# A graph network's read-back stage: the one-hot of three slots as three operations of 128 columns instead of one of 384

## The chip, the cores and the metric

The kernel runs on one core of a Trainium2 chip. A core has five engines that run their own instruction streams and meet only at semaphores: TensorE (matmul), VectorE, ScalarE, GpSimd and SyncE, beside 16 DMA engines. The metric is the device time of one execution in microseconds (us), from which the median of several runs is taken.

## The reference

Two graph layers over 6250 nodes with 128 features and 100000 edges, each followed by a residual and a layer norm. Everything is fp32. The edges come sorted by `dst`.

```python
# layer 0: messages over the edges, maximum over the edges of a dst node
h = x @ W1 + b1
e = concatenate([h[dst], h[src] - h[dst]], axis=-1)
m = relu(relu(e @ W2 + b2) @ W3 + b3)
x = layernorm(x + relu(segment_max(m, dst, num_segments=6250)))
# layer 1: weighted rows of the dst nodes, summed over the edges of a src node
msgs = edge_weight[:, None] * x[dst]
AX = segment_sum(msgs, src, num_segments=6250)
out = layernorm(x + AX @ WL.T + bL)
```

The sum of layer 1 goes to `src`, by which the edges are not sorted. The change lies in that sum.

## The kernel before

The nodes stand in 49 blocks of 128, a node on a partition. The edges stand in 784 tiles of 128.

The program has four stages. The first prepares tables. The second computes layer 0's messages, four tiles at a time, and takes the running maximum. The third, for layer 1, gathers the rows of the `dst` nodes by one-hot matmuls, multiplies them by the edge weights and packs them by block of `src` nodes: a chunk of 256 edges is permuted (L1314) into 128 "fat" rows, and each fat row has three slots (`SL = 3`) of 129 numbers (`KW`): 128 features and, as the last one, the key of the node to which they belong. The fat rows go to the table `tab` in DRAM by an indirect DMA, so that all rows of a block stand together.

The fourth is the read-back, the stage of the change. `tab` is read as 392 tiles of 128 fat rows. As a tile may span several blocks, the work is a list of 440 pairs (tile, block) (`NPAIR`). For each pair:

1. SyncE and ScalarE in turn issue one DMA of 200 KB into one of ten buffers `loaded` (L516 to L521, L699 to L704), as soon as the matmuls of the pair ten before are done.
2. VectorE (`pair_hot`, L1043 to L1050) builds the one-hots of the three slots in one of five buffers `node_hot`: element n of slot q is 1 where `n + key_off == key`. `key_off` has one column per pair, the same number on all partitions, which moves the block's nodes onto the keys; the key is a column of `loaded` that differs by partition and slot.
3. TensorE (`pair_sum`, L1336 to L1342) multiplies each slot's one-hot with its 128 features and sums the three in one of five PSUM banks. A matmul of fp32 is shown as two, so a pair has six MATMUL and six LDWEIGHTS.
4. VectorE (`pair_add`, L1051 to L1055) adds the bank to the block's 128 columns of the accumulator, whose position it has read into a register.

VectorE's order is written out: one-hot of pair r + 2, then addition of pair r. The loop (`pairs`) has 20 pairs a turn. At the start of each turn VectorE loads the 20 column positions into registers (L1058, TENSOR_LOAD) and at its end it branches (L1070). The first and the last turn stand outside the loop in plain code. After the last pair the second layer norm follows (statistics on VectorE, L937 to L948, the scaling on ScalarE, L723) and the result is stored.

In the profile, node_hot, loaded and the accumulator all carry the name `whole`, since they are parts of one large tensor, and key_off is a part of `scratch`.

Of the kernel before, what the change touches and what calls it, by code (L numbers as in the profile page):

```python
# [5 lines left out]
P = 128  # L6
D = 128
# [27 lines left out]
SL = 3  # L35
# [5 lines left out]
KW = D + 1  # L41
# [3 lines left out]
PU = 20  # L45
PL = 10
PS = 5
# [10 lines left out]
ALU = mybir.AluOpType  # L58
# [8 lines left out]
def gnn_kernel(nc, x, src, dst, edge_weight, W1, b1, W2, b2, W3, b3, WL, bL, out):  # L67
    ds = bass.ds
    IOA = bass.IndirectOffsetOnAxis
    with ExitStack() as ctx:  # L70
        def sb(name, shape, dt=F32):
            return ctx.enter_context(nc.sbuf_tensor(name, shape, dt))
# [29 lines left out]
        iota_f = sb("iota_f", [P, P])  # L102
# [95 lines left out]
        key_off = scratch  # L198
# [9 lines left out]
        loaded = l1(2 * GT * 132, PL * RW).rearrange("p (r w) -> p r w", w=RW)  # L208
        perm = l1(HX * D, 2 * GT * SLOTS).rearrange("p (s t e) -> p s t e", s=2, t=GT)
        fat = l1(HX * D + 2 * GT * SLOTS, RR * RW).rearrange("p (r w) -> p r w", w=RW)  # L210
        node_hot = l1(HX * D, PS * SL * P).rearrange("p (r q n) -> p r q n", q=SL, n=P)
# [84 lines left out]
        node_hot_done, sum_ps, sum_done, out_done, out_st = map(sem, ("node_hot_done", "sum_ps", "sum_done", "out_done", "out_st"))  # L296
# [3 lines left out]
        def grp(i, r, n=UN):  # L300
            return n * i + r
# [8 lines left out]
        def old(i, r, n=UN):  # L310

            return not isinstance(i, int) or n * i + r >= 0
# [414 lines left out]
        def _(dve):  # L727
# [8 lines left out]
            V = nc.vector  # L736
# [251 lines left out]
            for c, cols in enumerate(norm_cols):  # L988
                dve.wait_ge(seg_ld[c], 16 * NORM[c])
                for h in range(cols.start, cols.stop):  # L990
                    last = V.scalar_tensor_tensor(x1[:, h, :], rows[:, h, :], full[:, h:h + 1], x_sb[:, h, :], ALU.mult, ALU.add)
# [5 lines left out]
                for h in range(cols.start, cols.stop):  # L997
                    last = V.tensor_scalar(x1[:, h, :], x1[:, h, :], rstd[:, h:h + 1], shift_by[:, h:h + 1], ALU.mult, ALU.add)
# [44 lines left out]
            def pair_hot(i, r):  # L1043
                dve.wait_ge(pair_ld[r % PL], PAIRS0[r % PL] + 16 * (PU // PL * i + r // PL + 1))
                if old(i, r - PS, PU):
                    dve.wait_ge(sum_ps, grp(i, r - PS, PU) + 1)
                V.scalar_tensor_tensor(node_hot[:, r % PS, :, :], iota_f[:, :].unsqueeze(1).to_broadcast([P, SL, P]), key_off[:, ds(grp(i, r, PU), 1)],  # L1047
                                       loaded[:, r % PL, 0:SL * KW].rearrange("p (q w) -> p q w", w=KW)[:, :, D:KW].to_broadcast([P, SL, P]),
                                       ALU.add, ALU.is_equal).then_inc(node_hot_done, 1)

            def pair_add(i, r, at):  # L1051
                dve.wait_ge(sum_ps, grp(i, r, PU) + 1)
# [4 lines left out]
            def pairs(i):  # L1057
                _, at = nc.values_load_multi_w_load_instructions(  # L1058
                    acc_at[0:1, ds(PU * i, PU)], engines=bass.OrderedEngineSet([mybir.EngineType.DVE]), min_val=0, max_val=(NBK - 1) * D,
                    skip_runtime_bounds_check_because="a pair's block of nodes is one of the 49")  # L1060
                for r in range(PU):
                    if not isinstance(i, int) or PU * i + r + 2 < NPAIR:
                        pair_hot(i, r + 2)
                    pair_add(i, r, at[r])

            dve.wait_ge(fat_ps, K)
            for r in range(2):
                pair_hot(0, r)
# [303 lines left out]
```

## Time and profile before

| | us |
|---|---|
| median of 3 runs (2445.63 to 2449.2) | 2447.39 |
| the profiled execution's own time | 2444.32 |
| its span, from first to last instruction | 2442.5 |
| TensorE busy (matmul) | 2088.0 |
| VectorE busy | 1571.2 |
| GpSimd busy | 1271.5 |
| ScalarE busy | 926.3 |
| mean granted TensorE clock | 0.964 of full speed |

The stages in the span: tables to about 120 us, layer 0 to about 1100, the first norm and the node products to about 1200, layer 1's packing to 2047, the read-back from 2049 to 2412, the second norm to the end. Busy times are sums over all of them, so what a change in one stage is worth has to be read in that stage. The durations that the profile shows for VectorE's operations overlap: an operation starts before the one ahead of it is shown as ended. Where the pace is wanted, the distance from start to start has to be taken.

### The profile page before, as it was taken

The page shows a single profiled execution, that of the slowest core. Times are in us where ns is not written, and L with a number is a line of the kernel's source. Part 1 is how long each engine was busy: PE and PEld are TensorE (multiplying, and loading weights), DVE is VectorE, ACT ScalarE, POOL GpSimd, SP SyncE. Part 2 cuts the span into 40 slices and gives each one's busy share as a digit, 9 for nine tenths or more (in the row PEclk, how much of TensorE's full clock was granted, in tenths as well). Part 3 has the DMA queues.
Part 4 walks back from the last instruction along what each step waited for, and adds up shares of the span by engine and source line. Part 5 has one row for each costly group of instructions (what it writes and reads, how often), then busy time and mean ns, then how long its engine had stood idle before and what let it go on. Part 6 is the DMA issues. An engine that isn't in the chain of part 4 may idle for free.

```text
span 2442.5 us, 65559 instructions
## 1 busy us (share of the span) xinstructions
PE 2088.0 (85%) x16726; PEld 1885.5 (77%) x16726; DVE 1571.2 (64%) x4270; ACT 926.3 (38%) x2581; POOL 1271.5 (52%) x1307
## 2 busy tenths in 40 slices
PE   7699877878888887762799999999999998998894
PEld 7587666666666666642699999999999998888894
DVE  6487666666666666677355555555555555898897
ACT  3444333333333333332255555555555552000003
POOL 6777777777777777758244444444444442000000
PEclk9799999999999999986799999999999999999997
DMA  5577766666666666641455555555555555888885
GB/s 145 162 208 209 192 183 182 182 182 184 182 181 181 182 184 182 182 123 44 119 172 173 171 171 173 171 173 170 172 172 171 173 170 185 254 250 250 250 255 159
DMA packets 533166, 441.02 MB, mean 181 GB/s; under 512 B 63527, under 2 KB 498179, under 8 KB 533036
## 3 DMA queue, kind: packets, MB, share of 16 engines
q1 hardware_dynamic: 445072, 252.92, 37.3%
q0 software_dynamic: 53312, 138.17, 18.4%
q10 hardware_dynamic: 34652, 48.67, 6.7%
q14 instruction: 106, 0.87, 0.1%
q8 instruction: 24, 0.39, 0.1%
HBM read 294.01 MB, written 145.49 MB: 180 GB/s over the span
## 4 chain that ended last, share of the span: by engine, by line
PE 51%; POOL 31%; issue 12%; DVE 2%; DMA 2%; DVEq 1%; ACT 1%; ACTq 0%; SPq 0%; POOLq 0%
POOL whole L384 27%; PE z_ps L1314 12%; PE t_ps L1314 11%; PE m_ps L1293 7%; PE z_ps L1341 5%; PE s_ps L1302 4%; PE m_ps L1341 4%; PE t_ps L1341 3%; POOL whole L390 2%; DVEq L1058 1%; POOL m L373 1%; DMA whole<-q_tab,src_ti 1%; PE m_ps L1223 1%; ACT whole L723 1%; PE m_ps L1224 1%
## 5 line engine op out<-in xcount | busy, mean ns | idle before, releaser
L384 POOL DMA_INDIRECT whole<-q_tab,src_ti x784 | 752.8, 960 | 239.1 <-issue 234.8
L406 POOL DMA_INDIRECT tab<-whole,row_at x392 | 397.0, 1013 | 478.5 <-ACT whole L677 360.5
L1022 DVE TENSOR_SCALAR whole<-iota_n,late 128x384 f32<-128x384 f32 x784 | 292.6, 435 | 410.2 <-PE z_ps L1314 208.1
L1223 PE MATMUL m_ps<-ident,whole 128*128 128x128 f32 x1568 | 321.2, 287 | 177.7 <-DMA whole<-q_tab,src_ti 161.6
L1223 PEld LDWEIGHTS m_ps<-ident,whole 128*128 128x128 f32 x1568 | 239.8, 193 | 214.7 <-DMA whole<-q_tab,src_ti 128.6
L1224 PE MATMUL m_ps<-oh,win 128*128 128x128 f32 x1568 | 306.2, 277 | 0.0
L1047 DVE SCALAR_TENSOR_TENSOR whole<-iota_f,scratch,whole 128x384 f32<-128x384 f32 x440 | 273.1, 621 | 48.5 <-PE m_ps L1341 34.8
L610 ACT ACTIVATE m<-m_ps,bias 128x512 f32<-128x512 f32 x196 | 134.7, 687 | 426.3 <-PE m_ps L1224 423.8
L1314 PE MATMUL z_ps<-whole 128*128 128x129 f32 x2352 | 291.0, 281 | 0.0
L1314 PE MATMUL t_ps<-whole 128*128 128x129 f32 x2352 | 288.6, 279 | 0.0
L1314 PEld LDWEIGHTS z_ps<-whole 128*128 128x128 f32 x2352 | 272.3, 193 | 1.5
L1314 PEld LDWEIGHTS t_ps<-whole 128*128 128x128 f32 x2352 | 269.9, 192 | 1.5
L664 ACT ACTIVATE whole<-m_ps,late 128x128 f32<-128x128 f32 x784 | 223.5, 368 | 111.7 <-PE m_ps L1293 111.7
L907 DVE TENSOR_TENSOR_SCAN run<-row_bc,run,z_ps 128x512 f32<-128x512 uint8 x195 | 247.7, 1270 | 2.7 <-ACT z_ps L615 2.4
L1224 PEld LDWEIGHTS m_ps<-oh,win 128*128 128x128 f32 x1568 | 240.8, 194 | 0.0
L894 DVE TENSOR_TENSOR scratch<-s_ps,blk_oh 128x196 f32<-128x196 f32 x196 | 70.9, 362 | 263.1 <-PE s_ps L1210 257.6
L1293 PE MATMUL m_ps<-win,oh 128*128 128x128 f32 x1568 | 209.0, 277 | 7.5 <-DMA win<-xw_tab 7.5
L1236 PE MATMUL z_ps<-m,w 128*128 128x512 f32 x392 | 213.7, 627 | 0.0
L1293 PEld LDWEIGHTS m_ps<-win,oh 128*128 128x128 f32 x1568 | 192.5, 193 | 7.7 <-issue 7.7
L615 ACT ACTIVATE z_ps<-z_ps,bias 128x512 f32<-128x512 f32 x196 | 129.8, 662 | 170.2 <-PE z_ps L1236 169.3
L1245 PEld LDWEIGHTS t_ps<-ident,run 128*128 128x128 f32 x784 | 97.7, 141 | 108.4 <-issue 101.2
L1341 PE MATMUL z_ps<-whole 128*128 128x128 f32 x1056 | 143.9, 286 | 32.4 <-DVE whole L1047 32.4
(248 smaller groups left out, 3178.2 us busy)
## 6 DMA issues: line engine op xcount, KB each, us to landing
win<-p_tab SPq DMA_DIRECT2D x784, 64.0 KB
seg_tab<-run_e SPq DMA_DIRECT2D x196, 256.0 KB
win<-xw_tab SPq DMA_DIRECT2D x784, 64.0 KB
whole<-tab ACTq DMA_DIRECT2D x220, 200.0 KB
whole<-tab SPq DMA_DIRECT2D x220, 200.0 KB
row_bc<-seg_row_tab SPq DMA_DIRECT2D x196, 128.0 KB
whole<-q_tab,src_ti POOLq DMA_INDIRECT x784
row_bc<-seg_row_tab SPq DMA_DIRECT2D x196, 64.0 KB
```

The lines of the kernel that those rows point to most:

```text
L384: pool.indirect_dma_start(qg[:, g % RING, j, :], None, q_tab[:, :], IOA(ap=src_ti[:, t:t + 1], axis=0)).then_inc(q_ld[g % RING], 16)
L406: pool.indirect_dma_start(tab[:, :], IOA(ap=row_at[0:FR, k:k + 1], axis=0), fat[0:FR, k % RR, :], None).then_inc(fat_st[k % RR], 16)
L664: nc.scalar.activation(mt[:, s, j, 0:D], m1_ps[:, s, j * D:(j + 1) * D], ACT.Copy, scale=w_t[:, ds(GT * grp(i, r) + j, 1)])
L907: V.tensor_tensor_scan(run[:, s, :], row_bc[:, r % RB, GE:2 * GE], z_ps[:, s, :], first, ALU.mult, ALU.max).then_inc(run_done, 1)
L1022: last = V.tensor_scalar(perm[:, s, j, :], iota_n[:, 0:SLOTS], slot_t[:, ds(GT * grp(i, r) + j, 1)], None, ALU.is_equal)
L1047: V.scalar_tensor_tensor(node_hot[:, r % PS, :, :], iota_f[:, :].unsqueeze(1).to_broadcast([P, SL, P]), key_off[:, ds(grp(i, r, PU), 1)], ...
L1223: mm(m1_ps[:, s, c], lhsT=qg[:, r % RING, j, :], rhs=ident[:], start=True, stop=False)
L1224: last = mm(m1_ps[:, s, c], lhsT=win[:, r % UN, j, :], rhs=oh[:, s, c], start=False, stop=True)
L1236: mm(z_ps[:, s, :], lhsT=w3[:], rhs=m1[:, s, :], start=True, stop=True).then_inc(z_done, 1)
L1293: last = mm(m1_ps[:, s, c], lhsT=oh[:, s, c], rhs=win[:, r % UN, j, :], start=True, stop=True)
L1314: last = mm(fat_bank[s][0:FR, c, q * KW:(q + 1) * KW], lhsT=perm[:, s, CK * c + j, q * FR:(q + 1) * FR], rhs=mt[:, s, CK * c + j, 0:KW], s ...
L1341: last = mm(sum_bank[r % PS], lhsT=node_hot[:, r % PS, q, :], rhs=loaded[:, r % PL, q * KW:q * KW + D], start=q == 0, stop=q == SL - 1)
```

## The change

`pair_hot` no longer issues one `scalar_tensor_tensor` over three slots (128 partitions x 384 elements, the key read as a second tensor that repeats each key 128 times) but three `tensor_scalar`, one per slot, of 128 x 128 elements. Each has two per-partition scalars: the pair's column of `key_off` and the slot's key. The arithmetic is the same: add, then compare for equality. The waits in front and the one signal behind the last of them stay.

```diff
                     dve.wait_ge(sum_ps, grp(i, r - PS, PU) + 1)
-                V.scalar_tensor_tensor(node_hot[:, r % PS, :, :], iota_f[:, :].unsqueeze(1).to_broadcast([P, SL, P]), key_off[:, ds(grp(i, r, PU), 1)],
-                                       loaded[:, r % PL, 0:SL * KW].rearrange("p (q w) -> p q w", w=KW)[:, :, D:KW].to_broadcast([P, SL, P]),
-                                       ALU.add, ALU.is_equal).then_inc(node_hot_done, 1)
+                for q in range(SL):
+                    last = V.tensor_scalar(node_hot[:, r % PS, q, :], iota_f[:, :], key_off[:, ds(grp(i, r, PU), 1)],
+                                           loaded[:, r % PL, q * KW + D:q * KW + D + 1], ALU.add, ALU.is_equal)
+                last.then_inc(node_hot_done, 1)
```

VectorE's instructions at the start of a turn of the loop, before. `acc_at` holds the column positions, `m_ps` is one of the PSUM banks, `row_ld2` counts the loads of a buffer of `loaded`, `sum_ps` the finished matmuls of pairs, and ISA and REGISTER_ALU set registers or wait:

```order
L1058 TENSOR_LOAD acc_at
L1044 ISA
L1046 REGISTER_ALU [waits row_ld2]
L1047 ISA [waits sum_ps]
L1047 SCALAR_TENSOR_TENSOR whole<-iota_f,scratch,whole 128x384
L1052 REGISTER_ALU
L1055 ISA [waits sum_done,sum_ps]
L1055 TENSOR_TENSOR whole<-whole,m_ps 128x128
```

The same place after the change:

```order
L1059 TENSOR_LOAD acc_at
L1044 ISA
L1046 REGISTER_ALU [waits row_ld2]
L1048 ISA [waits sum_ps]
L1048 TENSOR_SCALAR whole<-iota_f,scratch,whole 128x128 x3
L1053 REGISTER_ALU
L1056 ISA [waits sum_done,sum_ps]
L1056 TENSOR_TENSOR whole<-whole,m_ps 128x128
```

Three operations stand where one stood. The register instructions and the waits are the same in number and place; the address of the pair's `key_off` column is computed once for the three.

VectorE at the end of a turn, from the last one-hot to the branch, before and then after:

```order
L1047 ISA [waits sum_ps,row_ld1]
L1047 SCALAR_TENSOR_TENSOR whole<-iota_f,scratch,whole 128x384
L1055 ISA [waits sum_done,sum_ps]
L1055 TENSOR_TENSOR whole<-whole,t_ps 128x128
L1070 REGISTER_ALU
L1070 COMPARE_AND_BRANCH
```

```order
L1048 ISA [waits sum_ps,row_ld1]
L1048 TENSOR_SCALAR whole<-iota_f,scratch,whole 128x128 x3
L1056 ISA [waits sum_done,sum_ps]
L1056 TENSOR_TENSOR whole<-whole,t_ps 128x128
L1071 REGISTER_ALU
L1071 COMPARE_AND_BRANCH
```

Here too only the operation itself is another; nothing stands at another place of the order. No other engine's order is changed.

## Rows read from the trace of the kernel before

**Rows 1.** The page's costly groups: the edited operation (busy, mean ns; idle before it).
```profile
L1047 DVE SCALAR_TENSOR_TENSOR whole<-iota_f,scratch,whole 128x384 f32<-128x384 f32 x440 | 273.1, 621 | 48.5 <-PE m_ps L1341 34.8
```
**Rows 2.** Busy times by window: PE, PEld, DVE, ACT, POOL, clock, DMA share, GB/s.
```profile
2049.00:2412.00 363.00, 326.13 (x2640) 320.73 (x2640) 322.27 (x879) 0.00 (x0) 0.00 (x0) 0.99 0.83 249
...
400.00:600.00 200.00, 159.76 (x1267) 126.43 (x1268) 132.12 (x313) 74.31 (x158) 151.72 (x159) 1.00 0.68 184
...
1100.00:1180.00 80.00, 27.55 (x122) 25.79 (x123) 55.65 (x228) 15.94 (x57) 55.28 (x46) 0.59 0.14 36
```
**Rows 3.** Waits, 2100 to 2442 us: total, times, longest.
```profile
DVE whole L1047 <- PE m_ps L1341: 31.6, 19, 1.7
PE z_ps L1341 <- DVE whole L1047: 29.5, 19, 1.6
```
**Rows 4.** Timeline of VectorE, read-back stage: start us, duration us, instruction.
```profile
2088.38 0.62 DVE L1047 SCALAR_TENSOR_TENSOR whole<-iota_f,scratch,whole 128x384 f32<-128x384 f32 x1 [1.74 <-PE m_ps L1341]
...
2100.72 0.63 DVE L1047 SCALAR_TENSOR_TENSOR whole<-iota_f,scratch,whole 128x384 f32<-128x384 f32 x1
...
2410.14 0.30 DVE L1055 TENSOR_TENSOR whole<-whole,m_ps 128x128 f32 x1
2410.34 0.63 DVE L1047 SCALAR_TENSOR_TENSOR whole<-iota_f,scratch,whole 128x384 f32<-128x384 f32 x1
2410.87 0.30 DVE L1055 TENSOR_TENSOR whole<-whole,z_ps 128x128 f32 x1
```
**Rows 5.** Timeline, TensorE's weight loads: six of a pair, and a single one.
```profile
2085.04 0.74 PEld L1341 LDWEIGHTS t_ps<-whole 128*128 128x128 f32 x6
...
2199.91 0.19 PEld L1341 LDWEIGHTS t_ps<-whole 128*128 128x128 f32 x1
```
**Rows 6.** Between two turns: last addition, load of positions (min/median/max ns), two turns' first one-hots.
```profile
2086.36 0.28 DVE L1055 TENSOR_TENSOR whole<-whole,t_ps 128x128 f32 x1
...
L1058 DVEq TENSOR_LOAD <-acc_at x22: 1349/1355/1611, 2052.8 to 2396.5; - x22
...
2186.32 0.62 DVE L1047 SCALAR_TENSOR_TENSOR whole<-iota_f,scratch,whole 128x384 f32<-128x384 f32 x1 [1.70 <-PE m_ps L1341]
...
2202.66 0.62 DVE L1047 SCALAR_TENSOR_TENSOR whole<-iota_f,scratch,whole 128x384 f32<-128x384 f32 x1 [1.70 <-PE m_ps L1341]
```
**Rows 7.** L998 and L991: durations ns (min/median/max), and eight in a row.
```profile
L998 DVE TENSOR_SCALAR whole<-whole,rstd,shift_by x49: 339/344/453, 1109.0 to 1170.3; 128x128 f32<-128x128 f32 x49
...
L991 DVE SCALAR_TENSOR_TENSOR whole<-whole,full x49: 325/347/352, 1103.7 to 1165.9; 128x128 f32<-128x128 f32 x49
...
1117.24 2.14 DVE L998 TENSOR_SCALAR whole<-whole,rstd,shift_by 128x128 f32<-128x128 f32 x8
...
1122.04 2.19 DVE L991 SCALAR_TENSOR_TENSOR whole<-whole,full 128x128 f32<-128x128 f32 x8 [2.66 <-DMA whole<-seg_tab,end_i]
```
**Rows 8.** Timeline, tensor_scalar of 128 elements with one scalar, sixteen and eight.
```profile
72.27 3.26 DVE L838 TENSOR_SCALAR win<-iota_f,in_col 128x128 f32<-128x128 f32 x16
75.45 1.67 DVE L838 TENSOR_SCALAR oh<-iota_f,in_col 128x128 f32<-128x128 f32 x8
```
**Rows 9.** tensor_scalar of 384 elements with one scalar: durations ns, and four in a row.
```profile
L1022 DVE TENSOR_SCALAR whole<-iota_n,late x784: 399/415/626, 1189.8 to 2039.3; 128x384 f32<-128x384 f32 x196
...
1500.53 1.41 DVE L1022 TENSOR_SCALAR whole<-iota_n,late 128x384 f32<-128x384 f32 x4 [2.17 <-PE z_ps L1314]
```
**Rows 10.** Timeline, two small operations of VectorE behind one another.
```profile
70.36 0.19 DVE L825 TENSOR_TENSOR full<-s_ps,start 128x28 f32<-128x28 f32 x1 [2.53 <-PE s_ps L1154]
70.46 0.18 DVE L826 TENSOR_SCALAR end_i<-s_ps 128x28 int32<-128x28 f32 x1
```
**Rows 11.** Timeline, start of the read-back stage (idle before, and its releaser, in brackets).
```profile
2053.40 2.90 PE L1341 MATMUL m_ps<-whole 128*128 128x128 f32 x12 [8.46 <-DVE whole L1047]
2054.50 0.62 DVE L1047 SCALAR_TENSOR_TENSOR whole<-iota_f,scratch,whole 128x384 f32<-128x384 f32 x1 [0.72 <-DMA whole<-tab]
...
2056.45 0.29 DVE L1055 TENSOR_TENSOR whole<-whole,m_ps 128x128 f32 x1 [0.46 <-PE m_ps L1341]
...
2057.71 0.29 DVE L1055 TENSOR_TENSOR whole<-whole,z_ps 128x128 f32 x1 [0.45 <-PE z_ps L1341]
```

## The prediction

> **What bounds the kernel now.** I read the page's table of costly groups first. The edited line, L1047, is one operation of VectorE on 128x384 elements, issued 440 times; each is shown with 621 ns, and 273 us are busy in it, 11% of the span [rows 1]. It lies only in the read-back stage, from 2049 us, when the first tiles of rows are asked for, to 2412 us, where the second layer norm begins. The busy-time table by windows shows which engines work there: TensorE and VectorE alone, GpSimd and ScalarE at zero, the DMA engines 83% busy, TensorE's granted clock 0.99 [rows 2]. So one of three things sets the pace: VectorE, TensorE or the transfers.
>
> The table of waits for the stage's last 342 us decides it. VectorE waits 31.6 us in 19 places and TensorE 29.5 us in 19 places, none longer than 1.7 us, and no transfer is in the list [rows 3]. Nineteen is the number of turns of the 20-pair loop in that window, so inside a turn neither waits visibly for the other. Both look full, and the timeline has to separate them.
>
> For VectorE the timeline gives the time from start to start, which is what counts: the 0.62 us shown for one operation overlaps the next one's start. The addition at 2410.14 takes 0.20 until the one-hot starts at 2410.34, and that takes 0.53 until the next addition starts at 2410.87 [rows 4]. Over seventeen pairs (2088.38 to 2100.72) the pace is 12.34/17 = 0.726 us a pair, the sum of the two [rows 4]. For TensorE I take the weight loads, since matmul ends are modelled. Six of them, one pair's work, span 0.74 us, and one alone is 0.19, so they start (0.74 - 0.19)/5 = 0.11 us apart and a pair needs 6 x 0.11 = 0.66 us [rows 5]. That leaves 0.066 us a pair in which TensorE waits, too short for the table of waits. VectorE is the bound, by a tenth, and TensorE is next.
>
> Between two turns there is a fixed cost: from the last addition (2086.36) to the next one-hot (2088.38) 2.02 us instead of 0.20, in which VectorE's queue loads 20 column positions for 1.35 us [rows 4, 6]. A turn is 19 x 0.726 + 0.53 + 2.02 = 16.34 us, and from 2186.32 to 2202.66 it is 16.34 [rows 6].
>
> **What the change does to a pair.** Removed: one operation over 384 elements (0.53 us, start to start). Added: three over 128 elements, each with two per-partition scalars, a column of key_off and the key column of the slot. The addition (0.20), the waits and the single signal after the last one-hot stay; the register instructions in front are the same count, as the change section shows, so dispatch gets two instructions more and nothing else. All engines but VectorE are untouched.
>
> The price of one new operation is the whole case. The trace has no tensor_scalar of this line, but it has its shape. L998 is a tensor_scalar of 128x128 fp32 in SBUF with two per-partition scalars: eight run in 2.14 us with the last one shown at 0.344 (median), so (2.14 - 0.344)/7 = 0.257 us start to start [rows 7]. This is the value I take, as the nearest row.
>
> Two other rows explain it, and so give the bounds. L838 is the same shape with one scalar: 16 starts in 75.45 - 72.27 = 3.18 us, 0.199 each [rows 8]. L1022, tensor_scalar of 384 elements with one scalar at a moving address, runs four in 1.41 us with a median of 0.415: 0.332 each [rows 9]. So 256 more elements cost 0.133 us, about half a nanosecond an element, and 128 of them 0.067; the rest, 0.132, is fixed. L991, scalar_tensor_tensor of 128 elements with one scalar, is (2.19 - 0.347)/7 = 0.263 [rows 7]; the present 0.53 for 384 is 0.267 more for 256 elements, so that operation pays about one nanosecond an element and the same fixed 0.13. The addition, with no scalar, is 0.20 at about one nanosecond an element, so fixed 0.07. Each per-partition scalar thus costs about 0.06. The change halves the price of an element (0.40 to 0.20 us a pair) but pays the fixed part three times and six scalar reads instead of one: 3 x 0.19 = 0.57 against 0.13.
>
> Low end for one new operation: 0.199, if the second scalar came free [rows 8]. High end: 0.263 + 0.06 = 0.322, if this operation ran at one nanosecond an element and paid two scalars [rows 7]. Below that low end stands only the 0.10 us at which two small operations on 28 columns start after one another at 70.36 and 70.46 [rows 10]; the operations of L838, also independent of each other, do not come closer than 0.199, which is why I give overlap little weight.
>
> **The sum.** A pair afterwards: 3 x 0.257 + 0.20 = 0.970 us, against 0.726; with the unrounded 0.2566 and 0.198 it is 0.968, so +0.242. TensorE's 0.66 then hides entirely. Pairs to which it applies: 440, less about four at the start. There two one-hots precede a wait of 0.72 for the third tile's transfer, and two additions wait for TensorE at its low clock, 0.46 the first and 0.45 the next [rows 11]; these waits swallow about 0.24 each. 436 x 0.242 = 105.5 us. The turn change keeps its 2.02 us, since the load of positions waits for nothing that the one-hots make; it starts at about the last addition. If three short operations let the queue run less far ahead, it starts up to 0.2 us later, 21 times, +4 us; I take 0 and keep 4 for the range. The tail (adding, norm, storing from 2412) only moves. Transfers: 249 GB/s were moved at the old pace [rows 2] and fewer are at the new, so they cost nothing. The profiled execution took 2444.3 us around a span of 2442.5; with 105.5 it becomes 2549.8, and the median of 2447.4 becomes **2552.9 us**, 4.3% slower.
>
> A rule of the Trainium skill speaks for a much cheaper change: the "Vector Engine (DVE) Microarchitecture Reference", section "Measured stream behaviour on trn2", gives a built-in operation 1.04 ns a column plus about 75 ns an instruction, and "VectorE: DVE Perf Modes", section "The perf-mode tier table", gives fp32 tensor_scalar in SBUF twice that rate. By these a pair would be 3 x (67 + 75) + 208 = 634 ns, against 683 before, as an estimate. The trace agrees with the rates and, for an operation without a scalar, with the fixed part (0.07), but not for those with scalars, where rows 7 and 8 show 0.13 and 0.19. By the trace the sum is +0.242 a pair; by the rule TensorE's 0.66 would become the pace.
>
> **Rivals.**
> 1. *The three pipeline behind one another* (this is also where the rule just named leads). With no dependence between them they would start, say, 0.10 to 0.17 apart. Below (0.726 - 0.198)/3 = 0.176 us an operation VectorE gets faster than now, and that is the point from which the sign turns. The floor is TensorE: 0.66 a pair, 436 x -0.066 = -29 us, 2419 us. For it: the 0.10 of rows 10. Against: rows 7 to 9. Chance 0.03, and 0.02 for landing within 0.2%.
> 2. *The second scalar is free*, since rows 7 are of a different arithmetic and in place: 3 x 0.199 + 0.198 = 0.795, +0.069 x 436 = +30 us, 2477 us. Against: the addition and L838 already show a scalar's price. Chance 0.05.
> 3. *No doubled rate* for this operation: 3 x 0.322 + 0.198 = 1.164, +0.438 x 436 = +191 us, 2638 us. Against: L1022, with the same comparison on the same kind of operand, has the doubled rate. Chance 0.04.
> 4. *TensorE's clock falls*, as its pauses grow from 0.07 to 0.31 us a pair. At the low level its first twelve matmuls take 2.90 us [rows 11], so six take 1.45; a stage wholly at that level would be paced by this, 436 x 0.72 = +315 us, 2760 us. For it: from 1100 to 1180 us, with TensorE a third busy, the granted clock was 0.59. Against: from 400 to 600 us, with TensorE idle a fifth of the time in longer pauses, it was 1.00 [rows 2], and a TensorE at the low level would be without a pause. Chance 0.02.
>
> **How the numbers follow.** My forecast has 0.84. Its own range comes from 0.251 to 0.264 an operation (about 8 us each way) and 4 us of the turn change: 2543 to 2568. For eight in ten I give **2538 to 2572**, which leaves out all four rivals, 0.16 together. What a measurement here can tell from no change is about 0.2%, 5 us. Slower: 0.84 + 0.05 + 0.04 + 0.02 = 0.95. Same: 0.02. Faster: 0.03.
>
> **What would show it.** In the changed kernel's profile the new line should have 1320 operations of about 0.34 us shown and 0.257 start to start (0.199 is rival 2, 0.32 rival 3, under 0.176 rival 1). The pace should be 0.97 us a pair and 21.2 us a turn, with 2.0 between turns. Weight loads should still come in sixes over 0.74, each six now after a pause, at a granted clock of 1.00. The stage should last 468 us instead of 363. If all intervals are as said and the stage is not longer, the bound was read wrongly.

## The result, and the profile after

The changed kernel takes 2547.52 us (median of 8 runs, 2545.89 to 2549.4) against 2447.48 for the kernel before (8 runs): 100.0 us more, a ratio of 1.0409 with a 95% interval of 1.0398 to 1.0421. The forecast was 2552.9, with a range of 2538 to 2572.

The profiled execution took 2549.1 us around a span of 2547.3. The edited line on the page of the changed kernel, the successor of [rows 1], with busy time, mean duration in ns and idle time before it:

```profile
L1048 DVE TENSOR_SCALAR whole<-iota_f,scratch,whole 128x128 f32<-128x128 f32 x1320 | 378.9, 348 | 42.9 <-PE m_ps L1342 29.9 <-DMA whole<-tab 12.8 <-issue 0.2
```

Its busy time grew from 273 to 379 us, by 106, where the kernel grew by 100. The read-back stage in the table of busy times by window, to be held against the first of [rows 2] (PE, PEld, DVE, ACT, POOL, granted clock, DMA share, GB/s):

```profile
2049.00:2516.00 467.00, 412.49 (x2635) 334.94 (x2636) 428.41 (x1758) 0.23 (x1) 1.60 (x2) 0.97 0.69 194
```

TensorE makes the same weight loads, about 2640, in 467 us instead of 363, and the transfers fell from 249 to 194 GB/s: both were waiting for VectorE. The table of waits says so directly for 2100 to 2540 us (total, times, longest). Beside the entries of [rows 3] it now has many short ones in which a weight load waits for the one-hot:

```profile
PE z_ps L1342 <- DVE whole L1048: 31.2, 20, 1.6
DVE whole L1048 <- PE m_ps L1342: 28.6, 20, 1.5
PEld z_ps L1342 <- DVE whole L1048: 25.1, 113, 0.2
PEld m_ps L1342 <- DVE whole L1048: 24.4, 110, 0.2
```

The steady part of a turn in the timeline, the successor of [rows 4, 5]:

```profile
2216.89 0.28 DVE L1056 TENSOR_TENSOR whole<-whole,m_ps 128x128 f32 x1
2217.03 0.74 PEld L1342 LDWEIGHTS z_ps<-whole 128*128 128x128 f32 x6 [0.22 <-DVE whole L1048]
2217.09 0.86 DVE L1048 TENSOR_SCALAR whole<-iota_f,scratch,whole 128x128 f32<-128x128 f32 x3
2217.86 0.28 DVE L1056 TENSOR_TENSOR whole<-whole,z_ps 128x128 f32 x1
2218.00 0.74 PEld L1342 LDWEIGHTS t_ps<-whole 128*128 128x128 f32 x6 [0.23 <-DVE whole L1048]
```

A pair takes 2217.86 - 2216.89 = 0.97 us. The addition takes 0.20 until the first one-hot starts, and the three together 0.77 until the next addition; with 0.86 shown for the three and 0.348 for one, they start (0.86 - 0.348)/2 = 0.256 us apart. TensorE loads its six weights in the old 0.74 and then stands 0.22 until the next one-hot is done.

Between two turns the changed kernel does better than was forecast. Its last addition, its load of positions (duration in ns min/median/max, then start) and its next one-hot, to be held against [rows 6]:

```profile
2203.41 0.28 DVE L1056 TENSOR_TENSOR whole<-whole,t_ps 128x128 f32 x1
...
L1059 DVEq TENSOR_LOAD <-acc_at x1: 1353/1353/1353, 2203.4 to 2203.4; - x1
...
2205.15 0.86 DVE L1048 TENSOR_SCALAR whole<-iota_f,scratch,whole 128x128 f32<-128x128 f32 x3 [1.45 <-PE m_ps L1342]
```

From addition to one-hot it is 1.74 us, where it was 2.02. The load is as long as before, but starts with the addition. In the kernel before it starts 0.3 us after it. That kernel's load and branch, at the turn whose last addition is at 2086.36:

```profile
L1058 DVEq TENSOR_LOAD <-acc_at x1: 1371/1371/1371, 2086.7 to 2086.7; - x1
...
L1070 DVEq COMPARE_BRANCH  x1: 68/68/68, 2086.2 to 2086.2; - x1
```

and the changed kernel's branch:

```profile
L1071 DVEq COMPARE_BRANCH  x1: 56/56/56, 2203.0 to 2203.0; - x1
```

Before, the queue reaches the branch 0.1 to 0.2 us ahead of the last addition's start, after the change 0.4 ahead.

### The profile page after: what moved, and what is told of

Read it like the earlier page. It is cut to its first block, busy times and chain, and to the rows that moved or that the text cites. A ratio compares the mean times of both kernels' runs of the same rounds, so it can differ in the third digit from the quotient of the medians.

```text
span 2547.3 us, 66439 instructions
## 1 busy us (share of the span) xinstructions
PE 2184.4 (86%) x16726; PEld 1908.1 (75%) x16726; DVE 1676.1 (66%) x5150; ACT 926.1 (36%) x2581; POOL 1275.0 (50%) x1307
## 4 chain that ended last, share of the span: by engine, by line
PE 37%; POOL 32%; issue 13%; DVE 12%; DVEq 3%; DMA 2%; ACT 1%; SPq 0%; ACTq 0%; POOLq 0%
POOL whole L384 28%; PE z_ps L1315 11%; PE t_ps L1315 11%; DVE whole L1048 7%; PE m_ps L1294 7%; PE s_ps L1303 4%; DVE whole L1056 3%; POOL whole L390 2%; POOL m L373 1%; PE z_ps L1342 1%; DMA whole<-q_tab,src_ti 1%; PE m_ps L1342 1%; DVEq L1056 1%; DVEq L1059 1%; DVEq L1048 1%
## 5 line engine op out<-in xcount | busy, mean ns | idle before, releaser
L1048 DVE TENSOR_SCALAR whole<-iota_f,scratch,whole 128x128 f32<-128x128 f32 x1320 | 378.9, 348 | 42.9 <-PE m_ps L1342 29.9
L1342 PE MATMUL z_ps<-whole 128*128 128x128 f32 x1056 | 166.2, 295 | 37.2 <-DVE whole L1048 32.5
```

Source lines behind the costliest of these rows:

```text
L1048: last = V.tensor_scalar(node_hot[:, r % PS, q, :], iota_f[:, :], key_off[:, ds(grp(i, r, PU), 1)], loaded[:, r % PL, q * KW + D:q * KW + ...
L1342: last = mm(sum_bank[r % PS], lhsT=node_hot[:, r % PS, q, :], rhs=loaded[:, r % PL, q * KW:q * KW + D], start=q == 0, stop=q == SL - 1)
```

## The experiments

The theory: VectorE paces the pairs; an operation of it costs 0.07 us, 0.06 more for each per-partition scalar that it reads, and its elements, at one nanosecond each or, for tensor_scalar in SBUF, at half of one; below 0.66 us a pair TensorE takes over. The main rival: the fixed cost belongs to an operation as such, whatever it reads.

**e1, the split alone.** In the changed kernel:

```diff
-                    last = V.tensor_scalar(node_hot[:, r % PS, q, :], iota_f[:, :], key_off[...],
-                                           loaded[:, r % PL, q * KW + D:q * KW + D + 1], ALU.add, ALU.is_equal)
+                    last = V.scalar_tensor_tensor(node_hot[:, r % PS, q, :], iota_f[:, :], key_off[...],
+                                                  loaded[:, r % PL, q * KW + D:q * KW + D + 1].to_broadcast([P, P]), ALU.add, ALU.is_equal)
```

> The three slots as three scalar_tensor_tensor of 128 elements (one per-partition scalar, the key as a repeated second tensor): the split alone, without the change of operation. Theory: an operation of VectorE costs 0.07 us fixed, 0.06 for each per-partition scalar it reads, and its elements, at one nanosecond each for this operation. So 0.263 us start to start, a pair 3 x 0.263 + 0.198 = 0.99 us, +0.26 on 436 pairs, less some 5 us between turns: about 2556 us. Rival: splitting is free and the cost of the changed kernel comes from tensor_scalar: about 2447 us.

Measured: 2559.01 us, ratio 1.0451 (1.0434 to 1.0468) to the kernel before, whose runs beside it had 2448.16. Its timeline:

```profile
2201.05 0.28 DVE L1056 TENSOR_TENSOR whole<-whole,m_ps 128x128 f32 x1
2201.25 0.87 DVE L1048 SCALAR_TENSOR_TENSOR whole<-iota_f,scratch,whole 128x128 f32<-128x128 f32 x3
2202.03 0.28 DVE L1056 TENSOR_TENSOR whole<-whole,m_ps 128x128 f32 x1
```

A pair is 0.98 us, near the 0.99 expected. The split alone costs 111 us, more than the whole change. The change of operation gives 11 of them back: half a nanosecond an element saves 0.067 us an operation and the second scalar takes 0.06 back, which leaves 0.007, three times on 436 pairs 9 us.

**e2, one scalar instead of two.** `key_off[...]` in the changed kernel becomes `1.0`.

> The changed kernel with the constant 1.0 in place of key_off, so that each of the three tensor_scalar reads one per-partition scalar (the shift by block is left out of the computation; same instructions, same number of arithmetic steps). Theory: 0.199 us start to start, a pair 0.795 us, +0.07 on 436 pairs, less 5: about 2472 us. Rival (the extra 0.06 us over the one-scalar operation of the first stage comes from the two arithmetic steps or from where the key lies, not from the second scalar): 0.257, no change against the changed kernel, about 2547 us.

Measured: 2468.58 us, ratio 1.0082 (1.0065 to 1.0099).

```profile
2200.41 0.28 DVE L1056 TENSOR_TENSOR whole<-whole,t_ps 128x128 f32 x1
2200.61 0.67 DVE L1048 TENSOR_SCALAR whole<-iota_f,whole 128x128 f32<-128x128 f32 x3
2201.20 0.28 DVE L1056 TENSOR_TENSOR whole<-whole,m_ps 128x128 f32 x1
```

The three take 0.59 instead of 0.77 until the next addition, so 0.197 each: the second scalar costs 0.06, and three of them are 79 of the changed kernel's 100 us. The rival would have left this kernel at 2547. The scalar that was removed is also the one whose address moves from pair to pair; e3, where the other one goes, shows that this is not what it costs.

**e3, no scalar.** The key too becomes a constant, `2.0`.

> The changed kernel with both scalars constants (the one-hots then depend on no data; the waits and matmuls stay). Theory: 0.133 us start to start, so VectorE would need 3 x 0.133 + 0.198 = 0.60 us a pair and TensorE becomes the bound at 0.66: 29 us less than before, about 2418 us. Rival (0.13 us fixed per operation whatever it reads): 0.20 start to start, about 2472 us.

Measured: 2424.06 us, ratio 0.9899 (0.9882 to 0.9915).

```profile
2200.55 0.29 DVE L1056 TENSOR_TENSOR whole<-whole,m_ps 128x128 f32 x1
2200.76 0.49 DVE L1048 TENSOR_SCALAR whole<-iota_f 128x128 f32<-128x128 f32 x3
2201.22 0.29 DVE L1056 TENSOR_TENSOR whole<-whole,m_ps 128x128 f32 x1
```

With 0.22 shown for one, they start (0.49 - 0.22)/2 = 0.135 us apart, as expected: the key's scalar, at a fixed address, cost the same 0.06 as the other. Three operations without a scalar, 0.405 us by their starts, are now cheaper than the one with its scalar (0.53). A pair takes 0.67, TensorE's pace, where VectorE alone would need 0.60. So neither the split nor the count of operations decides by itself, but the count times what each one reads. For operations without a scalar the trace agrees with the Trainium skill, "Vector Engine (DVE) Microarchitecture Reference", section "Measured stream behaviour on trn2" (1.04 ns a column and about 75 ns an instruction): with half a nanosecond an element, as [rows 8, 9] show it, that is an estimate of 67 + 75 = 142 ns against 135 measured.

**e4, the one operation without its scalar.** In the kernel before, `key_off[...]` becomes `1.0`.

> The kernel before, one operation of 384 elements, with the constant 1.0 in place of key_off (the shift by block is left out of the computation). Theory: 0.53 - 0.06 = 0.47 us, a pair 0.665 us, just at TensorE's 0.66: about 2421 us. Rival (fixed cost per operation whatever it reads): 2447 us.

Measured: 2426.0 us, ratio 0.9906 (0.9889 to 0.9922).

```profile
2200.82 0.28 DVE L1055 TENSOR_TENSOR whole<-whole,t_ps 128x128 f32 x1
2201.02 0.55 DVE L1047 SCALAR_TENSOR_TENSOR whole<-iota_f,whole 128x384 f32<-128x384 f32 x1
2201.49 0.28 DVE L1055 TENSOR_TENSOR whole<-whole,m_ps 128x128 f32 x1
```

0.47 us instead of 0.53, on another operation and another number of elements: the scalar's 0.06 again. e3 came out 6 us above its number, 4 of them since the pace that TensorE allows is 0.67 and not 0.66 (436 x 0.01). e4 came out 5 us above; its pair of 0.667 instead of 0.665 explains 1 of them, and the rest is open.

**e5, less work for TensorE.** In the kernel before, `for q in range(SL)` of `pair_sum` becomes `range(SL - 1)`.

> The kernel before with TensorE multiplying only two of the three slots (the third slot's rows are left out of the sum); VectorE's work is the same. Theory: VectorE is the bound at 0.726 us a pair and TensorE has 0.066 to spare, so nothing changes: 2447 us, within 2. Rival (TensorE paces the pairs and VectorE follows): a third of TensorE's work gone, at least 20 us less.

Measured: 2450.85 us, ratio 1.0019 (1.001 to 1.0029). A third less of TensorE's work gains nothing, so VectorE was the bound. But it is 4.3 us slower, which the theory had not foreseen. The stage in the table of windows, TensorE's wait at the turns from 2100 to 2400 us, and the timeline:

```profile
2049.00:2412.00 363.00, 311.18 (x1717) 245.47 (x1717) 319.89 (x859) 0.00 (x0) 0.97 (x1) 0.91 0.82 247
...
PE z_ps L1341 <- DVE whole L1047: 32.4, 18, 1.8
...
2202.43 0.28 DVE L1055 TENSOR_TENSOR whole<-whole,m_ps 128x128 f32 x1
...
2203.15 0.27 DVE L1055 TENSOR_TENSOR whole<-whole,z_ps 128x128 f32 x1
```

The pair is still 0.72 to 0.73, but the granted clock is 0.91 in the mean instead of 0.99. TensorE, which now pauses 0.20 us in each pair and 1.8 at a turn, falls to the low one of its two levels (1.2 of 2.4 GHz) for a stretch in 16 turns, and such a turn is 0.4 us longer (starts of the load of positions 16.7 us apart against 16.32). The changed kernel has the same in five of its turns (0.97). One of them, from 2207.4 on, and the stretch after it:

```profile
2207.40:2210.80 3.40, 3.40 (x19) 3.25 (x18) 3.40 (x15) 0.00 (x0) 0.00 (x0) 0.56 0.46 121
2211.00:2215.00 4.00, 3.94 (x30) 3.44 (x29) 3.93 (x17) 0.00 (x0) 0.00 (x0) 0.97 0.67 195
```

19 matmuls in 3.4 us against 30 in 4.0. Its pair of 0.97 us has room for most of that, which is why the five falls cost it about 2 us in all.

**e6 and e7, turns of 10 pairs.** `PU = 20` becomes `PU = 10` in the kernel before and in the changed one. This is meant to tell whether the shorter turn change is what the forecast missed.

> The kernel before with 10 pairs a turn, so 22 turn changes more. Each costs 1.8 us, or less if loading 10 positions is shorter than loading 20: 2472 to 2488 us.

> The changed kernel with 10 pairs a turn. Theory: with short operations VectorE's queue runs further ahead and starts the load of positions about 0.25 us earlier against the last addition, so each turn change is that much cheaper than in the kernel with one long operation; with twice the turns the distance between the two kernels shrinks from 100 us to about 94.5. Rival (turn changes cost both the same, and the 5 us missing from the forecast are elsewhere): the distance stays 100 us or grows.

Measured: 2520.1 us for e6, ratio 1.0305 (1.029 to 1.0319), and 2606.99 for e7, ratio 1.066 (1.0645 to 1.0674). The distance is 86.9 us, less than the 94.5 of the theory, and e6 missed its range by 32 us. The first reason is the load of positions. Two successive turns of e6 (duration in ns, then start):

```profile
L1058 DVEq TENSOR_LOAD <-acc_at x1: 2299/2299/2299, 2164.7 to 2164.7; - x1
...
L1058 DVEq TENSOR_LOAD <-acc_at x1: 1066/1066/1066, 2176.0 to 2176.0; - x1
```

Ten positions are 40 bytes. The loads alternate between 1.07 and 2.30 us, as their start alternates between a multiple of 16 bytes and one of 8. The second reason is the clock: mean 0.92 in both read-back stages, and a turn with a fall is 1.35 us longer in e6 (11.33 against 9.98), where TensorE has nothing to spare, but only 0.4 in most of e7's (12.7 against 12.25). The times add up. From the last addition to the next one-hot e6 has 21 changes of 1.66 and 22 of 2.88, less 0.20 each 90 us, where the kernel before has 21 of 1.99, 38 us; with 16 falls of 1.35 that is 52 + 22 = 74 us, and 73.5 were measured. The same sum for e7 (1.55 and 2.78 against 1.75, falls of some 9 us less the changed kernel's own 2) gives 53 + 7 = 60, and 59.5 were measured. The turn changes thus add 52 and 53 us, practically the same, and the distance shrank by the falls of the clock alone. An earlier load is worth 0.10 to 0.11 us a change here, on 43 changes the same 5 us in all as the 0.24 on 21 changes in the kernels with 20 pairs, so it does not grow with the number of turns, as the theory had it. That the turn change is shorter after the change is shown by the traces; that this pair of runs would prove it was wrong.

**e8, e9 and e10, a version without the scalar that keeps the result.** A table `iota_w` holds the numbers 1 to 6272 on every partition (one iota of GpSimd, 5.4 us, in the packing stage). The block's 128 columns of it are picked by the register `at`, which holds 128 x block, so that the shift by `key_off` is not needed:

```diff
-                V.scalar_tensor_tensor(node_hot[:, r % PS, :, :], iota_f[...].to_broadcast([P, SL, P]), key_off[...], keys, ALU.add, ALU.is_equal)
+                V.tensor_tensor(node_hot[:, r % PS, :, :], iota_w[:, ds(at, P)].unsqueeze(1).to_broadcast([P, SL, P]), keys, ALU.is_equal)
```

As the one-hots run two pairs ahead, e8 loads 22 positions a turn.

> The same result as the reference, by one tensor_tensor of 384 elements without a per-partition scalar: the column numbers of all 49 blocks stand in a table of 6272 columns, and the block's 128 are picked by the register that already holds the accumulator's position. Theory: 0.47 us instead of 0.53, a pair 0.665 us, at TensorE's 0.66; loading 22 positions a turn instead of 20 may cost 2 us in all: about 2423 us, faster than both. Rival (the moving address of a tensor costs as much as a scalar, or TensorE's need is higher than read): 2440 to 2450 us.

Measured: 2463.07 us, ratio 1.0069 (1.0055 to 1.0083). A miss: slower than before, although a pair takes 0.667 us as expected. Its load of positions (ns), the wait at a turn, and the stage in the table of windows:

```profile
L1049 DVEq TENSOR_LOAD <-acc_at x23: 862/1822/1844, 2050.0 to 2416.2; - x23
...
PE z_ps L1351 <- DVE whole L1058: 35.8, 17, 2.1
...
2049.00:2431.00 382.00, 330.56 (x2649) 326.07 (x2647) 304.64 (x879) 0.65 (x2) 2.45 (x3) 0.92 0.78 238
```

(The 862 ns are a load of two positions ahead of the first turn.) Two positions more make the load 0.47 us longer, TensorE's pause grows from 1.6 to 2.1, and the clock is 0.92 in the mean: 15 turns with a fall last 17.46 us, the others 15.83. (The text on record for e9 says 16: it counts the first turn, which still has the low clock of the stage's start, as in every kernel here.) The falls cost 15 x 1.63 = 24 us and the longer turn changes (2.56 us against 1.99) 12 more, where the shorter pair gains 436 x 0.059 = 26.

> As e8, but a turn loads 24 positions (96 bytes) instead of 22 (88 bytes), of which two are unused. In e8 the load took 1.82 us against 1.35 for 20 positions, TensorE's pause at a turn grew from about 1.6 to 2.1 us, and in 16 turns its granted clock fell for 3.4 us, which made such a turn 1.6 us longer. In e6 the loads of 10 positions took 1.07 and 2.30 us in turn, which goes with whether they start at a multiple of 16 bytes. Theory: a load of whole 16-byte pieces takes about 1.45 us, the pause stays near 1.7, the clock stays up in most turns, a pair is at TensorE's 0.67 us: a turn of 15.4 us instead of 16.33, about 2427 us, faster than both kernels. Rival (the load's time grows with the count of positions, and the clock falls as in e8): 1.9 us and more, about 2463 us.

Measured: 2459.69 us, ratio 1.0054 (1.004 to 1.0068).

```profile
L1049 DVEq TENSOR_LOAD <-acc_at x23: 685/1604/1629, 2051.1 to 2412.5; - x23
...
2214.20:2217.60 3.40, 3.40 (x20) 3.40 (x20) 2.72 (x8) 0.00 (x0) 0.00 (x0) 0.55 0.42 111
2218.00:2221.00 3.00, 3.00 (x28) 3.00 (x28) 2.85 (x9) 0.00 (x0) 0.00 (x0) 1.00 0.64 182
```

24 positions load faster than 22, 1.60 against 1.82 (the 685 ns are a load of four), so the count alone does not set the time, but slower than the 1.45 expected. TensorE's pause is still 1.9 us, and 15 turns have a fall like the one from 2214 us. The rival was nearer.

> As e8, with the load of a turn left at 20 positions: the one-hots whose position is in a register (18 of 20 in a turn) use the table of column numbers and no scalar, the other two keep the operation of before. Result as the reference. e9 took 1.60 us for its load of 24, TensorE's pause stayed above 1.9 us and its clock fell in 15 turns, so it was no gain. Theory: what spoils e8 and e9 is the longer pause at a turn, which brings the clock down; with the pause of before (1.6 us) the clock stays up, as it did in e4, 18 pairs a turn go from 0.726 to 0.667 and two stay: 22 x 18 x 0.059 = 23 us less than before, about 2424 us, the first version faster than both. Rival (TensorE at a pace of 0.667 with any pause loses its clock, or the table's moving address is the trouble): 2445 to 2463 us.

Measured: 2430.29 us, ratio 0.9932 (0.9918 to 0.9945) against 2447.18. This is faster than both kernels, with the full result. Its stage in the table of windows and its longest wait of TensorE:

```profile
2049.00:2396.00 347.00, 307.23 (x2639) 301.68 (x2639) 299.97 (x875) 0.99 (x2) 2.91 (x3) 0.99 0.85 262
...
PE z_ps L1350 <- DVE whole L1054: 28.4, 19, 1.5
```

No turn has a fall (from the third on they take 15.4 us), at the same pace and with the same table as e8; what differs is the load and the pause behind it, and the two pairs in 20 that keep the scalar. So in this stage, with TensorE nearly full inside the turns, pauses of 1.5 to 1.6 us at the turns went without a fall (the kernel before, e3, e4, e10), and those of 1.9 and 2.1 did not. Where it also pauses 0.22 us in each pair, as in the changed kernel, falls came with 1.6 us too, in five turns. It gained 17 us of the 23 expected. In its profile the read-back, from its first one-hot to the norm (2058.42 to 2398.43), is 340.0 us against 359.8, so 20 of them are there; the stage also begins later than in the profile of the kernel before, by 6 us, of which the changed kernel, which has no table to build, shows 4. Whether the iota in GpSimd's queue takes the rest was not tried.

## Why the prediction was right, and where it was off

- *VectorE is the bound, TensorE next with 0.066 us to spare.* Right: e5 takes a third of TensorE's work away for no gain, and e3 stops at TensorE's pace. That pace was sized a little low, 0.66 against 0.67.
- *0.257 us for one new operation, from L998.* Right: 0.256. The explanation by a price for each scalar held in e2, e3 and e4 (0.06 each time), and that for elements in e1.
- *0.968 us a pair, +0.242 on 436 pairs, 105.5 us.* The pair is 0.97, by the median of all pairs 0.966 or 0.967, so this term is 105.
- *The turn change keeps its 2.02 us, or costs up to 4 us more in all.* This step failed, in its sign. Its median is 1.75 us, and 1.99 in the kernel before (the 2.02 was one of the longer ones), which over 21 turn changes is 5.0 us less. The turn is 20.88 us, not 21.2. The queue reached the branch earlier, not later. The prediction allowed for three short operations that hold the queue back; the traces show it 0.2 us further ahead. What sets that lead is not isolated: e1 has 1.72 us, e2 1.81, e4 1.98 and e3, with the shortest operations, 2.10, so it is not shortness as such. In these kernels the change is rather shorter where a pair's one-hots take longer (0.79 us in e1, 0.77 in the changed kernel, 0.59 in e2, 0.53 before), as if the queue gained on the engine meanwhile, but no run varied that alone.
- *TensorE's clock falls* was a rival with 0.02, priced at +315 us for a whole stage. It happened in part, in five turns and for about 2 us. The prediction held the clock safe because TensorE would have no pause at the low level; the runs show short falls instead, which a stage with room hides (0.4 us) and one without does not (1.35 to 1.63 us).
- Summed: 105 - 5 + 2 = 102. In the two profiles the stage from the first one-hot to the last addition is 460.6 us against 359.5 (+101.1), and the medians differ by 100.0. The two terms that were missed have opposite signs, so the forecast is nearer than its worst term by luck. The prediction's own range adds up to 2545 to 2565 from the parts that it names, a little narrower than the 2543 to 2568 that it states.
- The rivals of an overlap, of a free second scalar and of a lost doubled rate are out: the operations start 0.256 us apart, not 0.10 to 0.176, not 0.199 and not 0.322.
- The rule that spoke for a cheap change fits the operations without a scalar (e3); those with two take 0.256 us, 0.11 more than its 0.142.

## What to carry to other kernels

Before an operation of VectorE is split into shorter ones at a faster rate, count what each piece pays for itself: here 0.07 us and 0.06 for each per-partition scalar, 0.19 in all, which outweighs the half a nanosecond saved on each of 128 elements, 0.07. Where the engine that sets the pace reads a per-partition scalar that could be a choice of address, the scalar's 0.06 us can be saved; e10 does it for 18 pairs in 20. After each gain, look at the pauses of TensorE too: a version with a faster pair (e8) lost more by a pause of 2.1 us at every turn, 36 us with its falls of the clock, than the 26 us that it gained by the pair.

## What the runs showed of the hardware that was not expected

- Loading positions into VectorE's registers took 1.35 us for 20 (80 bytes, starting at a multiple of 16 in `acc_at`), 1.60 for 24, 1.82 for 22, 0.69 for 4 and 0.86 for 2, and for 10 in turn 1.07 and 2.30 where the start is in turn a multiple of 16 bytes and one of 8. Loads whose length or start is no multiple of 16 bytes were slow for their count; why is not shown.
- Taking work from TensorE alone made the kernel slower by 0.19% (0.1 to 0.29), as its granted clock went from 0.99 to 0.91 in the stage.
